# Fused two-layer transformer kernel: gate products, mixture blocks and expert banks moved on TensorE

## What was changed

- At the start TensorE runs nine products of the identity with itself, into a bank that nobody reads, as soon as the identity is made. The products for the gates come after all six opening projections.
- In the last step of attention ScalarE runs one Silu on a spent tile of one column.
- In the scan's last chunk the turning of the first group is split over the two slots of round 2, and the six passes of the first two hidden blocks go into the slots of rounds 5, 6 and 7 (`first_block`), in place of filler products. GpSimd makes the low part of that group's input ahead of two subtractions instead of behind them. The blocks, activations and drains after round 7 shift by one.
- In the last two groups of the mixture, expert pairs go round four banks (two of them those in which rows were turned) in place of two.

```diff
@@ -481,6 +481,7 @@
                         self.chunk_high(act, NW + 3, 3 * WCH)
+                        act.activation(cond[:, 0, 0, 0:1], cond[:, 0, 0, 0:1], ACT.Silu)
                     for g in range(KVH):
@@ -694,10 +695,12 @@
             def _(pe):
+                pe.wait_ge(s["const_made"], 1)
+                for _ in range(9):
+                    pe.matmul(num[:, 0, 0:P], ident[:], ident[:], start=True, stop=True)
                 pe.wait_ge(s["silu_done"], 1)
...
                 pe_vectors(pe, SA, GA, True)
-                pe.wait_ge(s["const_made"], 1)
@@ -727,9 +730,8 @@
                         pe_vectors(pe, SB_, GB, True)
-                    if j == 4:
-                        pe.wait_ge(s["wide_done"], 1)
-                        pe_gates(pe)
+                pe.wait_ge(s["wide_done"], 1)
+                pe_gates(pe)
@@ -1425,15 +1427,15 @@
                         add_rope(c + 1, 0)
+                    if not nxt:
+                        pool.wait_ge(e_s["hi_done"], 1)
+                        pool.tensor_tensor(self.e_h_lo[:, 0], self.e_h[:], self.e_h_hi[:, 0].bitcast(F32), ALU.subtract
+                                           ).then_inc(e_s["hl_done"], 1)
                     if prev:
...
                         add_rope(c + 1, 1)
-                    if not nxt:
-                        pool.wait_ge(e_s["hi_done"], 1)
-                        pool.tensor_tensor(self.e_h_lo[:, 0], self.e_h[:], self.e_h_hi[:, 0].bitcast(F32), ALU.subtract
-                                           ).then_inc(e_s["hl_done"], 1)
                     if prev:
@@ -1533,14 +1535,14 @@
                     drain_out(NC - 2, b)
-                for m in range(1, 4):
+                for m in range(1, 5):
                     self.gelu(act, 0, m, kv_ps)
...
                 self.drain_group_norm(act, 1, g_ps)
-                self.gelu(act, 0, 4, kv_ps)
+                self.gelu(act, 0, 5, kv_ps)
                 for b in range(B):
                     drain_out(NC - 1, b)
-                for m in range(5, NH):
+                for m in range(6, NH):
                     self.gelu(act, 0, m, kv_ps)
@@ -1795,6 +1797,14 @@
+                def first_block(i):
+                    if i == 0:
+                        pe.wait_ge(self.moe_in, 16 * 4)
+                        pe.wait_ge(self.w_ready, NCH + 3)
+                        pe.wait_ge(e_s["hl_done"], 1)
+                    self.hidden(pe, 0, i // 3, kv_ps, range(i % 3, i % 3 + 1))
                 for c in range(NC):
@@ -1806,10 +1816,12 @@
                             k_turn(c + 1, 0)
-                        if n == 2 and not nxt:
-                            self.turn_group(pe, 0, kv_ps)
                         if n == 7 and ahead:
                             norm_turn(c + 2)
+                        elif n == 2 and not nxt:
+                            self.turn_group(pe, 0, kv_ps, range(0, 1))
+                        elif n >= 5 and not nxt:
+                            first_block(2 * (n - 5))
                         elif not long:
@@ -1825,6 +1837,15 @@
                             out_turn(c - 1)
+                            if nxt:
+                                idle_w(1)
+                            else:
+                                first_block(5)
+                        elif n == 2 and not nxt:
+                            self.turn_group(pe, 0, kv_ps, range(1, KD))
+                            idle_w(1)
+                        elif n >= 5 and not nxt:
+                            first_block(2 * (n - 5) + 1)
                             idle_w(1)
@@ -1840,30 +1861,26 @@
-                pe.wait_ge(self.moe_in, 16 * 4)
-                pe.wait_ge(self.w_ready, NCH + 3)
-                pe.wait_ge(e_s["hl_done"], 1)
-                self.hidden(pe, 0, 0, kv_ps)
                 pe.wait_ge(u_done, NC * NMB)
                 self.logits(pe, 0, z_ps)
-                self.hidden(pe, 0, 1, kv_ps)
+                self.hidden(pe, 0, 2, kv_ps)
                 last_rows(NC - 2)
-                for m in range(2, 4):
+                for m in range(3, 5):
                     self.hidden(pe, 0, m, kv_ps)
...
                 self.turn_group(pe, 1, g_ps)
-                self.hidden(pe, 0, 4, kv_ps)
+                self.hidden(pe, 0, 5, kv_ps)
                 out_turn(NC - 1)
-                self.hidden(pe, 0, 5, kv_ps)
+                self.hidden(pe, 0, 6, kv_ps)
                 last_rows(NC - 1)
-                for m in range(6, NH):
+                for m in range(7, NH):
                     self.hidden(pe, 0, m, kv_ps)
-    def turn_group(self, pe, g, turn):
+    def turn_group(self, pe, g, turn, ks=range(KD)):
...
         pe.wait_ge(s["xn_done"], GT * (g + 1))
-        for k in range(KD):
+        for k in ks:
             if g:
@@ -1985,18 +2002,20 @@
-    def hidden(self, pe, g, m, hid):
+    def hidden(self, pe, g, m, hid, passes=range(3)):
...
         cols = slice(m * P, (m + 1) * P)
-        for i, (ww, hh) in enumerate([(w_hi, h_hi), (w_lo, h_hi), (w_hi, h_lo)]):
+        for i in passes:
+            ww, hh = [(w_hi, h_hi), (w_lo, h_hi), (w_hi, h_lo)][i]
             for k in range(KD):
...
                                start=(i == 0 and k == 0), stop=(i == 2 and k == KD - 1))
-        mm.then_inc(s["hid_full"], 1)
+        if passes[-1] == 2:
+            mm.then_inc(s["hid_full"], 1)
@@ -2032,6 +2051,10 @@
             block = ctx.enter_context(nc.Block())
+            def pair_bank(g, k):
+                return expert[:, k % 2] if g < 2 or k < 2 else turn[:, k % 2]
@@ -2091,7 +2114,7 @@
                             dve.wait_ge(s["acc_step"], E * n + e)
-                        ins = dve.scalar_tensor_tensor(acc[:, n % 2], expert[:, k % 2, j * D:(j + 1) * D],
+                        ins = dve.scalar_tensor_tensor(acc[:, n % 2], pair_bank(g, k)[:, j * D:(j + 1) * D],
                                                        gates[:, g % 2, i, e:e + 1], acc[:, n % 2], ALU.mult, ALU.add)
@@ -2136,11 +2159,14 @@
                     for k in pairs:
-                        if 4 * n + k >= 2:
-                            pe.wait_ge(s["acc_step"], 2 * (4 * n + k - 1))
+                        if g < 2 or (g, i) == (2, 0):
+                            if 4 * n + k >= 2 and not (g == 2 and k >= 2):
+                                pe.wait_ge(s["acc_step"], 2 * (4 * n + k - 1))
+                        else:
+                            pe.wait_ge(s["acc_step"], 2 * (4 * n + k - 3))
                         for j in range(2):
                             e = 2 * k + j
-                            mm = pe.matmul(expert[:, k % 2, j * D:(j + 1) * D], act_t[g % 2][:, e, toks], w2[:, e, :],
+                            mm = pe.matmul(pair_bank(g, k)[:, j * D:(j + 1) * D], act_t[g % 2][:, e, toks], w2[:, e, :],
                                            start=True, stop=True)
```

## The computation

```python
mod = (_silu(L0_c) @ L0_wmod).reshape(...)        # sa, ca, ga, sb, cb, gb
...
# layer 1, attention: 64 sequential steps of 16 rows for each (batch, head)
def step(W, kv):
    kc, vc = kv
    z = jnp.einsum('bhsd,bhde->bhse', kc, W)
    grad = jnp.einsum('bhsd,bhse->bhde', kc, (z - vc) * inv_n)
    return (W - LR * grad, z)
...
# layer 1, feed-forward
top_logits, top_idx = jax.lax.top_k(xf @ gate_w, K)
top_gates = jax.nn.softmax(top_logits, axis=-1)
gates = jnp.sum(jax.nn.one_hot(top_idx, E) * top_gates[..., None], axis=1)
h = gelu(jnp.einsum('nd,edh->neh', xf, w1) + b1)
out_e = jnp.einsum('neh,ehd->ned', h, w2) + b2
routed = jnp.einsum('ne,ned->nd', gates, out_e)
shared = gelu(xf @ shared_w1 + shared_b1) @ shared_w2 + shared_b2
x = x + gb * (routed + shared)
```

## Where the time went without the edit

| what | value |
| --- | --- |
| median of 3 runs | 1020.46 us (1020.2 to 1021.85) |
| profiled execution | 1021.04 us, its span 1019.1 us |
| PE busy | 978.2 us (96%) |
| DVE busy | 676.8 us (66%) |
| ACT busy | 334.1 us (33%) |
| POOL busy | 254.6 us (25%) |
| attention | 0 to 538 us |
| feed-forward | 538 to 701 us |
| scan, with the first hidden blocks | 701 to 878 us |
| mixture, rest | 878 to 1019 us |

### One profiled run, no edit

The page is one execution under the profiler, slowest core; times in us unless marked ns, Lnnn a source line. Parts: engine busy times, 40 slices in busy tenths (PEclk is TensorE's granted clock), DMA queues, the critical chain, the costliest instruction groups (busy, mean ns, idle before and its releaser), DMA issues. The chain is left out here.

```text
span 1019.1 us, 15660 instructions
## 1 busy us (share of the span) xinstructions
PE 978.2 (96%) x5978; PEld 790.9 (78%) x5978; DVE 676.8 (66%) x1488; ACT 334.1 (33%) x606; POOL 254.6 (25%) x322
## 2 busy tenths in 40 slices
PE   6899999999999999999999999998999999999997
PEld 5688888888888888888877888886666667778875
DVE  6666766667666676666666977774667776476556
ACT  4333334333344333343333331221132233322220
POOL 2222212222123231222221000024244554211111
PEclk9799999999999999999999999999999999999999
DMA  9400000000000000000004000002554440000000
GB/s 295 149 1 1 1 1 1 1 1 1 1 1 1 1 1 1 1 1 1 1 22 139 0 1 1 1 1 43 137 123 95 94 85 21 5 18 11 13 20 21
DMA packets 33051, 33.37 MB, mean 33 GB/s; under 512 B 6857, under 2 KB 26834, under 8 KB 32978
## 3 DMA queue, kind: packets, MB, share of 16 engines
q1 hardware_dynamic: 32978, 32.38, 12.0%
HBM read 23.98 MB, written 8.13 MB: 32 GB/s over the span
## 5 line engine op out<-in xcount | busy, mean ns | idle before, releaser
L411 POOL TENSOR_TENSOR rope_sum<-rope_cos,rope_sin 128x512 f32<-128x512 f32 x80 | 115.3, 1442 | 257.9 <-DVE rope_sin L544 257.9
L449 ACT ACTIVATE rope_exp<-rope_sum 128x512 f32<-128x512 f32 x80 | 50.5, 631 | 206.9 <-POOL rope_sum L411 206.7
L832 PE MATMUL proj<-wo_sb,attn_out_t 128*128 128x256 f32 x512 | 113.3, 379 | 0.7 <-issue 0.7
L832 PEld LDWEIGHTS proj<-wo_sb,attn_out_t 128*128 128x128 f32 x512 | 96.0, 190 | 13.7 <-issue 1.3
L762 PE MATMUL num<-v_ones,score_masked 128*128 128x129 f32 x512 | 99.0, 275 | 1.3 <-DVE attn_out L616 1.3
L763 PE MATMUL num<-state,q_t 128*128 128x129 f32 x512 | 99.0, 275 | 0.0
L2094 DVE SCALAR_TENSOR_TENSOR m_acc<-m_expert,gates,m_acc 128x256 f32<-128x256 f32 x128 | 61.9, 484 | 46.4 <-PE m_expert L2143 39.6
L541 DVE TENSOR_TENSOR rope_cos<-proj,cos_sb 128x512 f32<-128x512 f32 x80 | 55.3, 691 | 54.0 <-PE proj L716 54.0
L762 PEld LDWEIGHTS num<-v_ones,score_masked 128*128 128x128 f32 x512 | 82.1, 191 | 8.4 <-issue 3.1
L716 PE MATMUL proj<-w_hi,a_h_hi 128*128 128x512 f32 x192 | 79.6, 496 | 2.9 <-DVE a_h_lo L529 1.7
L763 PEld LDWEIGHTS num<-state,q_t 128*128 128x128 f32 x512 | 77.7, 192 | 0.0
(11 more groups left out here) (256 smaller groups left out, 1886.3 us busy)
## 6 DMA issues: line engine op xcount, KB each, us to landing
kv_scratch<-t_kv SPq DMA_DIRECT2D x16, 256.0 KB, 2.2
kv_rows<-kv_scratch SPq DMA_DIRECT2D x32, 128.0 KB, 3.7
a_stage<-in_wqkv SPq DMA_DIRECT2D x6, 512.0 KB, 5.3
wo_sb<-in_wo SPq DMA_DIRECT2D x1, 2048.0 KB, 9.6
a_stage<-in_wgu SPq DMA_DIRECT2D x4, 512.0 KB, 9.7
out<-x_sb SPq DMA_DIRECT2D x16, 128.0 KB, 1.7
u_scratch<-u_rows SPq DMA_DIRECT2D x28, 64.0 KB, 2.9
t_u<-u_scratch SPq DMA_DIRECT2D x14, 128.0 KB, 2.1
```

The lines of the kernel that those rows point to most:

```text
L411: pool.tensor_tensor(y[:, parity], t1[:, parity], t2[:, parity], ALU.add).then_inc(s["y_done"], 1)
L832: mm = pe.matmul(proj[:, b, 0:D], o_t[:, i, :], wo[:, i, :], start=(i == 0), stop=(i == H - 1))
```

## Expected

TensorE was taken to bound nearly every phase. Start -2.8 us, scan -2.4 us and mixture -2.0 and -0.8 us sum to -8.0 us: 1012.5 us forecast, range 1009.5 to 1016.5, chance of faster by over 0.2% 0.92.

## Timing with the edit

New time over old: 0.9963, so close to no change.

The changed kernel takes 1018.77 us in the median of 19 runs (1012.64 to 1022.39), the kernel before 1021.64 us in runs on the same chips (1018.87 to 1028.21). The ratio is 0.9963, with a 95% interval of 0.9947 to 0.9978: faster by 2.2 to 5.4 us, 3.8 us in the middle (the two medians lie 2.9 us apart), where 8.0 us were forecast; 1018.77 us lies above the range that was forecast. The profiled execution is the one of 1018.77 us, span 1016.8 us, against 1019.1.

The account below looks back on a forecast made before the run.

Parts of the forecast that it names:

- the term for the start: Opening: nine early products may bring TensorE to its faster rate before the first projections, 0.7 us of the start's -2.8 us.
- A slower scan: Scan's last chunk: passes wait for GpSimd's low part, its delayed subtractions stall VectorE; 1023 us, chance of slower 0.03.
- The gate products behind the sixth projection: Opening: the sixth projection can start 2.4 us earlier, so the first step of attention begins about 2.1 us earlier.
- The early Silu: End of attention: moves a table load of 1.28 us, but the first Silu waited for its product anyway: 0.
- The last chunk and the blocks behind it: Scan: two hidden blocks moved -2.3 us, three pass rounds +0.2 each, split turn shortens round 2 by 0.7; together -2.4 us.
- The mixture: Last two groups: four banks let TensorE run ahead, three times 0.69, -2.0 us in the last, about -0.8 before.

## Looking back

### Why the change gave 3.8 us and not 8.0

**The main cause.** Nine products of the identity with itself, put ahead of the first work of TensorE, cost 5.9 us by the medians, some 750 us later, in the scan. They add 36 instructions to TensorE's stream, and with them a fetch of 16 KB of instructions stands in the moment when the rows for chunk 3 of the scan are written to DRAM. The fetch occupied one of the 16 DMA engines for 1.36 us, that engine's share of the write waited, and the write ended at 753.86; in the four kernels profiled without the products it ended 1.8 to 2.0 us after its issue, which here would be near 752.3. The rows came back later, and TensorE idled 2.45 us in place of 0.74. Behind that idle time the granted clock was at half for 10.2 us. In the profiled execution the wait cost 1.7 us and the half clock 4.3 us, out of 7.2 us lost in stretches whose code the change leaves alone; the changed stretches gained 9.5 us.

The cost is shown by taking the products out of the changed kernel (1012.86 us in place of 1018.77; ratio to the kernel before 0.9929, interval 0.9904 to 0.9954, in place of 0.9963; no fetch beside the write, TensorE idle 0.77 us, full clock) and by putting them alone into the kernel before (1027.45 us against 1021.55, ratio 1.0047, interval 1.0021 to 1.0073; the fetch beside the write, half clock for 10.2 us). The ratios put the cost lower than the medians, at 3.5 and 4.8 us. All four kernels profiled with the nine products had the fetch beside that write and half clock behind it; none of the four without them had either. The links from the fetch to the wait are read from the traces, one execution of each kernel; no run moved the fetch by another means than these products, such as as many instructions elsewhere.

The Trainium skill, page "DMA: Bandwidth & Descriptors", section "Queues, rings and completion order", says that each DMA engine goes round its queue rows and drains a whole packet of one before it turns to the next. The trace agrees: the instructions and the rows are in different queues (q8, q1), and the write's last 2 KB packets stand behind one packet of 16 KB that took 1.36 us.

**The step that failed** is the term for the start that counted the nine products as a gain of 0.7 us at their own place and put nothing on them elsewhere. They gained nothing there that the trace shows: with them the first projections' pairs of matmuls still took 1.05 us, and the first masked scores came at 39.58, without them at 39.73. Their only measured effect on the time is the loss in the scan. Without them the rest of the change gave 7.3 us by the ratio (interval 4.7 to 9.8), where the forecast of 8.0 leaves 7.3 without this term; that the two agree so well is luck, as single terms were off by more than half a microsecond, in both directions. A slower scan was named as the strongest way to the other side, but by another mechanism: a late low part of the first group's input from GpSimd. That did not happen; in the last chunk the low part was ready at 851.3 (start 848.96, 2.35 us), before the first pass at 852.16.

**The gate products behind the sixth projection: about the right size, but in part from the clock, for which the forecast had no term.** The forecast was 2.1 us. The first masked scores came 2.93 us earlier than in the kernel before, and 2.77 us earlier without the nine products. The sixth projection began at 28.62 in place of 31.09, 2.5 us earlier, where the forecast says 2.4. But the execution of the kernel before that was profiled had half clock from 25.6 to 29.0 us, in the gate products, which then took 4.80 us. In two other kernels with the gate products at the old place, one with only the mixture's four banks and one with only the nine products added, they ran at full clock. The first of the two, gate products and first masked scores:

```profile
26.19 3.62 PE L173 MATMUL num<-a_wmod,silu_cond_wide 128*128 128x256 f32 x16
...
40.49 0.69 DVE L602 TENSOR_TENSOR score_masked<-score,causal 128x512 f32<-128x512 f32 x1
```

Measured from there the move gives 0.7 to 1.6 us (40.41 and 40.49 against 38.94 to 39.73 in the four kernels with the products moved). About 2.0 of the 2.93 us are the clock of the execution that was traced. It was no rare one: its mean granted clock was 0.993, the median of 35 runs of the kernel before 0.994. With the products moved, half clock at that place cost nothing: the changed kernel had it from 24.4 to 27.8 us, and its first masked scores came as early as in the kernel without the nine products, which stayed at full. The same 2.0 us are in the 9.5 us that the changed stretches gained by the traces. What the move removed in every trace is an idle time of TensorE ahead of the first step, 4.66 to 5.04 us in the four traces of the old layout and 1.22 or 1.23 in the four of the new, and the half clock between 34 and 43 us that all four kernels with the old layout had and none with the new one.

**The early Silu: right, worth nothing.** It moved a table load of 1.28 us to an earlier place; the first Silu of feed-forward starts 1.67 us after the first product of its phase in both kernels (540.42 less 538.75, and 537.29 less 535.62).

**The last chunk and the blocks behind it: right in kind, 3.1 us and not 2.4.** A round with a pass took 2.34 us, as forecast, round 2 2.26 us in place of 2.92, and two blocks left the stretch behind the scan. With this piece alone put into the kernel before, the trace shows 3.04 us; the time of that kernel (ratio 0.9993, 0.9951 to 1.0036) is too noisy to show it.

**The mixture: right in kind, 3.4 us and not 2.8.** In the last group VectorE's waits between tiles are gone: 4.75 us a tile in place of 5.50, 2.25 us for the three boundaries. That is 0.75 us a boundary, where the forecast took the wait of 0.69. The group before gave 1.2 us and not 0.8. This piece alone measured a ratio of 0.9961 (0.9922 to 0.9999).

**Spread.** The changed kernel's 19 runs lie from 1012.64 to 1022.39 us. The four below 1014 us had a mean granted clock of 0.992 to 0.997, the others 0.983 to 0.992. These four are about as fast as the kernel without the early products, so the loss seems not to be in every execution; that is not shown, as only the one of 1018.77 was traced. How long the clock stays at half behind the delayed write differs: 3.4, 10.2, 10.2 and 13.7 us in four profiled kernels. Whether this widens the spread is not shown, as the kernel before spreads as far. The Trainium skill, page "TensorE: Matmul & The Clock Gate", section "Part 1: The HAM clock gate", calls the clock binary, 1.2 or 2.4 GHz; the trace agrees, the stretches shown here read 0.50 or 1.00.

**What stays open.** The fetch goes with TensorE's stream, one for each 256 of its instructions, but within that its place varies by some 130 instructions, and the traces do not show why. The one at issue came behind 8,880 to 8,886 records of TensorE with the nine products, behind 8,888 in the changed kernel without them and behind 8,965 to 8,973 in the other three kernels without them. The changed kernel without the products escaped by 1.0 us. A further 1.08 us of the changed kernel's loss in the profiled execution lies between attention and the scan, where the clock was at half for 6.8 us in place of 3.4. The kernel without the early products had no half clock there at all, the kernel before with them 3.4 us; whether the change has any part in that was not settled.

### What to carry to other kernels

A sum of the changed stretches is not yet a forecast where a recurrence waits on a round trip through DRAM with little slack: instructions added anywhere can move a fetch of instructions into it, so try such filler out with and without. Look for it by the packets of instruction queues beside a DMA that has become late, and line both traces up by the instructions of an engine whose order did not change; the steps of the difference show the losses in code that nobody touched. And where TensorE idles about two microseconds in such a recurrence, look for half clock behind it and count that too, not the wait alone. A gain read from one pair of traces may hold a clock that fell in only one of them: look at the same stretch in every kernel that left it alone.

### What the runs showed of the hardware that was not expected

A 16 KB fetch of instructions took 0.88 to 1.83 us of one DMA engine, and there is one for each 256 instructions of TensorE throughout the execution. When it met a 256 KB write of 2 KB packets (done 1.8 to 2.0 us after its issue in the four kernels where it did not) that write ended 3.2 to 3.9 us after its issue. 4.2 us of back-to-back products of 128 columns at the very start did not bring the matmuls 7 us later to the faster rate; in one of the four kernels the granted clock was at full from 5.9 us, but at half again from 9.3, before the projections began at 12.0. In the scan an idle time of 0.72 to 0.78 us of TensorE left the clock at full, one of 1.97 to 2.45 us was followed by 3.4 to 13.7 us at half. Elsewhere it need not be: an idle time of 2.33 us ahead of the sixth projection left the clock at full in the three kernels that had it.
